# Last chunk's residual on TensorE, slots by bit masks, rows stored tile by tile, and the first w1 split during the last scores

## The edit

- The last chunk's x and side logits are no longer added by VectorE. Two products with the identity put them into the bank first, and the fold accumulates on top; ScalarE then copies x and the logits out of the bank. The four tiles use banks of their own, and VectorE turns and divides all four tiles before it takes any statistics.
- The small constant is added to the variance on GpSimd; the multiplication of the logits by the reciprocal deviation becomes the scale of ScalarE's exponential, one per tile.
- The slot of a token comes from one number: the count within the expert plus the expert's first slot (a further product in the same bank) plus 2^23, so that its low seven bits are the row and the rest the tile; a compare against the expert's limit replaces the three compares and six updates.
- The last chunk's rows are stored tile by tile as x is made, and mean, deviation and gate in one further store.
- The first expert's w1 is split in quarters within the last chunk's slots (4 to 6 on ScalarE, 7 to 16 on VectorE) in place of after it, and VectorE no longer waits for the gathers to be issued.
- Slots of some other steps move by one to three (scans, divisions, folds, routing of the earlier chunks).

```diff
-PLACE_AT = (63, 69, 79)
-SLOT_AT = (72, 74, 94)
+PLACE_AT = (61, 70, 80)
+SLOT_AT = (72, 75, 93)
...
+HIGH1_AT = (4, 4, 6, 6)
+LOW1_AT = (7, 9, 15, 16)
+ADD_AT = 23
...
+    for q in range(4):
+        at(3 * SLOTS + HIGH1_AT[q], 22, "high1", 3, q)
+        at(3 * SLOTS + LOW1_AT[q], 22, "low1", 3, q)
...
     steps = []
-    for i in range(1 + TT):
-        if i < TT:
-            steps += [("divide", c, (1, n, i)) for n in range(3)]
-        if i:
-            steps += [("fold", c, i - 1), ("std", c, i - 1)]
-    return steps + [("pick", c, i) for i in range(3)] + [("place", c, 0), ("slot", c, 0)]
+    for i in range(TT):
+        steps += [("divide", c, (1, n, i)) for n in range(3)]
+    for i in range(TT):
+        steps += [("fold", c, i), ("std", c, i)]
+    return steps + [("pick", c, 0), ("pick", c, 1), ("place", c, 0), ("slot", c, 0)]
...
             def store_rows(c):
-                sp.wait_ge(gate_made, c + 1)
                 sl = slice(c * TT, (c + 1) * TT)
-                sp.dma_start(rows_t[:, sl, :], xr[:, sl, :]).then_inc(l_rows, 16)
+                if c < NCH - 1:
+                    sp.wait_ge(gate_made, c + 1)
+                    sp.dma_start(rows_t[:, sl, :], xr[:, sl, :]).then_inc(l_rows, 16)
+                else:
+                    for t in range(TT):
+                        sp.wait_ge(x1_made, t + 1)
+                        sp.dma_start(rows_t[:, c * TT + t, 0:D], xr[:, c * TT + t, 0:D]).then_inc(l_rows, 16)
+                    sp.wait_ge(gate_made, c + 1)
+                    sp.dma_start(rows_t[:, sl, D:ROW], xr[:, sl, D:ROW]).then_inc(l_rows, 16)
 
                 sp.dma_start(out_t[:, sl, :], xr[:, sl, 0:D]).then_inc(l_out, 16)
...
                 first_, last_ = (0, TT) if t is None else (t, t + 1)
-                pool.wait_ge(var2_made, c * TT + last_)
+                pool.wait_ge(aggr_made, c * TT + last_)
                 sl = slice(c * TT + first_, c * TT + last_)
+                steps.up(p.tensor_scalar(var2[:, first_:last_], xr[:, sl, D + 1], EPS, None, ALU.add))
+                steps.settle()
                 p.tensor_tensor(xr[:, sl, D + 1], var2[:, first_:last_], neghalf[:, first_:last_], ALU.pow).then_inc(rstd_made, last_ - first_)
...
-            pool.wait_ge(l_rows, 16 * NCH)
+            pool.wait_ge(l_rows, 16 * (NCH + TT))
...
             gather(0)
-            pool.engine_nop().then_inc(gathers_issued, 1)
             gather(1)
...
+            def last_bank(t):
+                return a_bank[1] if t == 0 else small(("fold", NCH - 1, 1)) if t == 1 else st_bank[t - 2]
+
+            def last_add(t):
+
+                tt = (NCH - 1) * TT + t
+                if t == 0:
+                    pe.wait_ge(scan_read, TT * AU * NCH)
+                    pe.wait_ge(xb_made, NCH)
+                    pe.wait_ge(side_made, NCH)
+                if t == 1:
+                    open_small(("fold", NCH - 1, 1))
+                if t > 1:
+                    pe.wait_ge(exp_done, 2 * UN * NCH)
+                ps = last_bank(t)
+                mm(ps[:, 0:D], ident[:, :], xr[:, tt, 0:D], start=True, stop=False, skip_group_check=True)
+                mm(ps[:, D:D + E], ident[:, :], sides[:, tt, :], start=False, stop=False, skip_group_check=True)
+
             def fold(c, t):
 
-                pe.wait_ge(att_made, TT * (2 * c + 1) + t + 1)
                 if c == 0 and t == 0:
                     pe.wait_ge(small_act, act_count(("fuse", 0)))
-                ps = open_small(("fold", c, t))
+                if c == NCH - 1:
+                    ps = last_bank(t)
+                    if t == 0:
+                        last_add(1)
+                        last_add(2)
+                    if t == 2:
+                        last_add(3)
+                else:
+                    ps = open_small(("fold", c, t))
+                pe.wait_ge(att_made, TT * (2 * c + 1) + t + 1)
                 for k in range(KC):
-                    ins = mm(ps[:, 0:D + E], att[:, k, t * P:(t + 1) * P], wp_sb[:, k, :], start=(k == 0), stop=(k == KC - 1))
+                    ins = mm(ps[:, 0:D + E], att[:, k, t * P:(t + 1) * P], wp_sb[:, k, :], start=(k == 0 and c < NCH - 1), stop=(k == KC - 1),
+                             skip_group_check=True)
                 ins.then_inc(small_full, 1)
...
-                terms = [(trib, onehot[:, t0:t0 + TT, :], 0)]
+                terms = [(trib, onehot[:, t0:t0 + TT, :], 0), (onesb, ebase[:, :].unsqueeze(1).to_broadcast([P, TT, E]), 0)]
...
+            def first_high1(quarter):
+
+                if quarter == 0:
+                    act.wait_ge(l_w1[0], 16)
+                    act.wait_ge(st_full, 2 * UN * (NCH - 1))
+                fs = slice(quarter * (F // 4), (quarter + 1) * (F // 4))
+                ins = a.activation(w1_hi[0][:, :, fs], w1_sb[0][:, :, fs], ACT.Copy)
+                if quarter == 3:
+                    ins.then_inc(w1hi_made, 1)
...
+            def folded(c, t):
+                if t == 0:
+                    act.wait_ge(onehot_made, c)
+                act.wait_ge(small_full, job_at[("fold", c, t)] + 1)
+                ps = a_bank[1] if t == 0 else small(("fold", c, 1)) if t == 1 else st_bank[t - 2]
+                a.activation(xr[:, c * TT + t, 0:D], ps[:, 0:D], ACT.Copy).then_inc(x1_made, 1)
+                a.activation(lg[:, t, :], ps[:, D:D + E], ACT.Copy).then_inc(small_act, 1)
+
             def likely(c):
-                act.wait_ge(scaled_made, c + 1)
-                a.activation(lex[:, :, :], scaled[:, :, :], ACT.Exp).then_inc(lex_made, 1)
+                act.wait_ge(below_made, c + 1)
+                act.wait_ge(rstd_made, (c + 1) * TT)
+                for t in range(TT):
+                    ins = a.activation(lex[:, t, :], below[:, t, :], ACT.Exp, scale=xr[:, c * TT + t, D + 1:D + 2])
+                ins.then_inc(lex_made, 1)
...
                 if stage == "split":
-                    act.wait_ge(l_w1[0], 16)
                     act.wait_ge(l_w2[0], 16)
                     act.wait_ge(st_full, 2 * UN * NCH)
                     act.wait_ge(pv_done, 3 * 2 * NCH)
-                    a.activation(w1_hi[0][:, :, :], w1_sb[0][:, :, :], ACT.Copy).then_inc(w1hi_made, 1)
                     a.activation(w2_hi[0][:, :, :], w2_sb[0][:, :, :], ACT.Copy).then_inc(w2hi_made, 1)
...
+                tt = c * TT + t
+                if c == NCH - 1:
+                    dve.wait_ge(x1_made, t + 1)
+                    steps.up(v.bn_stats(stats1[:, t, :], xr[:, tt, 0:D]))
+                    steps.settle()
+                    v.bn_aggr(xr[:, tt, D:D + 2], stats1[:, t, :]).then_inc(aggr_made, 1)
+                    return
                 ps = full(("fold", c, t))
-                tt = c * TT + t
                 v.tensor_tensor(lg[:, t, :], ps[:, D:D + E], sides[:, tt, :], ALU.add)
                 v.tensor_tensor(xr[:, tt, 0:D], ps[:, 0:D], xr[:, tt, 0:D], ALU.add).then_inc(small_dve, 1)
                 dve.wait_ge(small_dve, dve_count(("fold", c, t)))
                 steps.up(v.bn_stats(stats1[:, t, :], xr[:, tt, 0:D]))
                 steps.settle()
-                steps.up(v.bn_aggr(xr[:, tt, D:D + 2], stats1[:, t, :]))
-
-            def std(c, t):
-
-                first_, last_ = (0, TT) if t is None else (t, t + 1)
-                steps.settle()
-                sl = slice(c * TT + first_, c * TT + last_)
-                v.tensor_scalar(var2[:, first_:last_], xr[:, sl, D + 1], EPS, None, ALU.add).then_inc(var2_made, last_ - first_)
+                v.bn_aggr(xr[:, tt, D:D + 2], stats1[:, t, :]).then_inc(aggr_made, 1)
...
-                    dve.wait_ge(rstd_made, (c + 1) * TT)
-                    v.tensor_tensor(scaled[:, :, :], below[:, :, :], xr[:, sl, D + 1].unsqueeze(2).to_broadcast([P, TT, E]),
-                                    ALU.mult).then_inc(scaled_made, 1)
...
             def place(c):
 
                 sl = slice(c * TT, (c + 1) * TT)
+                dve.wait_ge(onehot_made, c + 1)
+                steps.up(v.tensor_tensor(lims[:, :, :], onehot[:, sl, :], limit[:, :].unsqueeze(1).to_broadcast([P, TT, E]), ALU.mult))
+                steps.settle()
+                steps.up(v.tensor_reduce(last[:, :], lims[:, :, :], AX_X, ALU.add))
                 ps = full(("place", c, 0))
-                dve.wait_ge(onehot_made, c + 1)
-                v.tensor_tensor(cum[:, sl, :], ps[:, 0:TT * E].rearrange("p (t e) -> p t e", e=E), onehot[:, sl, :],
-                                ALU.mult).then_inc(small_dve, 1)
-                steps.up(v.tensor_tensor(ebs[:, sl, :], ebase[:, sl, :], onehot[:, sl, :], ALU.mult))
+                v.scalar_tensor_tensor(out=cum[:, sl, :], in0=ps[:, 0:TT * E].rearrange("p (t e) -> p t e", e=E), scalar=WHOLE,
+                                       in1=onehot[:, sl, :], op0=ALU.add, op1=ALU.mult).then_inc(small_dve, 1)
                 dve.wait_ge(small_dve, dve_count(("place", c, 0)))
-                steps.settle()
```

(113 more changed lines are left out.)

7 lines of the change are left out of this document (3 added, 4 removed).

## The computation

```python
# x (2, 1024, 256), context (2, 154, 256), 16 heads of 16; softmax1 has one extra zero logit
x = x + xattn(layernorm(x), context, mask) @ Wproj + bproj
# the mixture of experts: 2048 tokens, 8 experts, capacity C = 384
logits = layernorm(x).reshape(2048, 256) @ router_w.T
probs = softmax(logits)
chosen_e, chosen_p = argmax(probs), max(probs)
pos = cumsum(one_hot(chosen_e))[own expert] - 1        # place of a token within its expert
kept = pos < C
buf[chosen_e, pos] = x_flat * kept                     # x_flat: layernorm(x), rows of 256
h = gelu(einsum("ecd,edf->ecf", buf, w1) + b1)         # f = 1024
y = (einsum("ecf,efd->ecd", h, w2) + b2)[chosen_e, pos] * (chosen_p * kept)
out = x + y
```

## The kernel as it stood

| what | before |
|---|---|
| median of three runs | 328.98 us |
| the profiled execution's own time | 328.16 us |
| its span in the trace | 326.4 us |
| TensorE busy | 281.4 us, 86% |
| VectorE busy | 216.4 us, 66% |
| ScalarE busy | 177.0 us, 54% |
| GpSimd busy | 154.1 us, 47% |
| TensorE busy from 180 to 200 us | 4.21 of 20 us, granted clock 0.59 |
| TensorE busy from 240 to 280 us | 40.00 of 40 us, granted clock 1.00 |

### Its profile

The page is one execution under the profiler, slowest core; times in us unless marked ns, Lnnn a source line. Parts: engine busy times, 40 slices in busy tenths (PEclk is TensorE's granted clock), DMA queues, the critical chain, the costliest instruction groups (busy, mean ns, idle before and its releaser), DMA issues.

```text
span 326.4 us, 5514 instructions
## 1 busy us (share of the span) xinstructions
PE 281.4 (86%) x1813; PEld 196.5 (60%) x1826; DVE 216.4 (66%) x549; ACT 177.0 (54%) x313; POOL 154.1 (47%) x210
## 2 busy tenths in 40 slices
PE   1989799989999999997997304999999999999870
PEld 0646354444544445443533203999999999999860
DVE  3788176575997478876787855878575584656750
ACT  6443846544426642354546040789794796785740
POOL 6689981791023000100010227168988877745542
PEclk9999999999999999999999755799999999999996
DMA  7965086002640181003015444746476665711000
GB/s 246 267 155 114 10 197 251 1 2 71 137 93 1 43 240 45 2 1 134 3 53 196 140 138 96 276 157 209 143 228 219 196 201 163 208 24 38 4 19 13
DMA packets 31188, 38.63 MB, mean 118 GB/s; under 512 B 6531, under 2 KB 24471, under 8 KB 31153
## 3 DMA queue, kind: packets, MB, share of 16 engines
q1 hardware_dynamic: 28849, 33.05, 34.1%
q0 software_dynamic: 2304, 5.14, 6.1%
HBM read 24.93 MB, written 8.03 MB: 101 GB/s over the span
## 4 chain that ended last, share of the span: by engine, by line
PE 77%; DVE 9%; ACT 4%; issue 4%; DMA 2%; POOL 1%; POOLq 0%; DVEq 0%; ACTq 0%
PE bank L1178 16%; PE bank L1191 14%; PE bank L998 5%; PE bank L974 5%; PE bank L977 5%; PE bank L1001 4%; PE bank L1049 4%; PE bank L937 4%; PE bank L938 4%; PE bank L871 3%; PE bank L981 2%; PE bank L1157 2%; PE bank L861 2%; DMA rows<-xr 1%; DVE mx L1526 1%
## 5 line engine op out<-in xcount | busy, mean ns | idle before, releaser
L1309 ACT ACTIVATE pt<-bank 128x512 f32<-128x512 f32 x80 | 46.7, 596 | 46.2 <-PE bank L977 32.5
L1526 DVE TENSOR_REDUCE mx<-bank 128x4 f32<-128x512 f32 x64 | 41.9, 681 | 10.2 <-PE bank L938 9.7
L811 POOL TENSOR_TENSOR w_lo<-w_sb,w_hi 128x512 fp32r<-128x512 f32 x28 | 35.2, 1290 | 22.2 <-ACT w_hi L1440 22.2
L1433 ACT ACTIVATE h<-bank,b1T 128x256 f32<-128x256 f32 (+1 forms) x64 | 34.5, 539 | 20.3 <-PE bank L1178 18.8
L753 POOL TENSOR_TENSOR xr<-var,neghalf 128x1 f32<-128x1 f32 (+1 forms) x7 | 5.3, 756 | 79.1 <-DVE var L1584 79.1
L1191 PE MATMUL bank<-w_hi,h_hi 128*128 128x256 f32 x136 | 40.0, 294 | 0.4 <-DVE h_lo L1795 0.3
L1191 PE MATMUL bank<-w_lo,h_hi 128*128 128x256 f32 x136 | 38.4, 282 | 0.0
L1191 PE MATMUL bank<-w_hi,h_lo 128*128 128x256 f32 x136 | 38.3, 281 | 0.0
L977 PE MATMUL bank<-qs,ks_main 128*128 128x512 f32 x64 | 36.4, 583 | 1.9 <-issue 1.9
L1795 DVE TENSOR_TENSOR h_lo<-h,h_hi 128x256 fp32r<-128x256 f32 (+1 forms) x64 | 30.2, 487 | 7.7 <-ACT h_hi L1434 6.9
L938 PE MATMUL bank<-kd_hi,q_hi 128*128 128x512 f32 x64 | 35.2, 583 | 0.0
(11 more groups left out here) (202 smaller groups left out, 623.8 us busy)
## 6 DMA issues: line engine op xcount, KB each, us to landing
w_sb<-in_L_ffn_w_dram SPq DMA_DIRECT2D x16, 1024.0 KB, 5.7
qs<-q_hi SPq DMA_DIRECT2D x32, 128.0 KB, 2.4
rows<-xr SPq DMA_DIRECT2D x4, 520.0 KB, 3.3
xr<-in_x_dram SPq DMA_DIRECT2D x4, 512.0 KB, 5.2
qs<-q_lo SPq DMA_DIRECT2D x16, 128.0 KB, 2.4
out_dram<-xr SPq DMA_DIRECT2D x4, 512.0 KB, 4.2
ks_main<-k_dram SPq DMA_DIRECT2D x12, 64.0 KB, 2.2
wkv_sb<-in_L_xattn_Wkv_dram SPq DMA_DIRECT2D x1, 512.0 KB, 5.1
```

The source lines that it names most:

```text
L811: p.tensor_tensor(w2_lo[e % 2][:, fs, :], w2_sb[e % 2][:, fs, :], w2_hi[e % 2][:, fs, :].bitcast(F32), ALU.subtract).then_inc(w2lo_made, 1)
L1309: a.activation(pt[:, n % UN, :], st_bank[n % 2][:, :], ACT.Exp, scale=SCALE).then_inc(exp_done, 1)
L1433: a.activation(h32[:, f % HB, 0:width], h_bank[f % 4][:, 0:width], ACT.Gelu, bias=b_)
L1526: v.tensor_reduce(mx[:, t, 4 * u:4 * u + 4], scan_bank(c, n)[:, :].rearrange("p (h m) -> p h m", h=4), AX_X, ALU.max).then_inc(scan_read, 1)
```

## Forecast, written ahead of the run

The prediction took the stretch between the last attention sums and first expert, where engines take turns, as the bound: 3.7 + 0.5 - 0.7 = 3.5 us less, giving 325.5 us, range 323.2 to 328.2.

## Measured

Faster: a run takes 1.6% less time than it did.

The changed kernel takes 323.49 us (median of four runs, 322.33 to 325.01) against 329.37 us for the kernel before (median of four runs, 327.94 to 329.83). The ratio is 0.9841, with a 95% interval of 0.9813 to 0.9870: 5.9 us less. The two profiled executions differ by only 3.15 us: the one before is near the fastest of its kernel, the one after is the slowest of its kernel. Up to the first transposes of the experts the changed kernel is 5.32 us ahead; behind them it loses 2.2 us again, as the experiments show.

What follows compares the result with a forecast made beforehand.

Steps and rivals of the forecast that it cites:

- Two branches of nearly equal length: Between last scores and first expert: rows landed at 188.9, slots near 188.6; gathers need both, so both must shorten.
- The tail up to the gate: Rows branch: four divisions end about 181.0, last fold about 182.9, store at 186.4, including 0.3 us for ScalarE's copy.
- 3.7 us less: Rows branch before the gathers: remaining store takes 2.5 us instead of 4.07, landing at 188.9 against 192.61.
- 0.7 us: Last chunk's scores: 1.91 us of w1_hi on ScalarE, added with w1_lo on VectorE, shows in part, costing 0.7 us.
- 0.5 us: Between gathers and first normalisation: 1.29 us of w1_lo leaves, but gathers must land anyway, so 0.5 us less.
- The experts keep the gain: Experts behind the tail: limited by TensorE, so they keep the 3.5 us gained ahead of them.
- The rival for slower: Early w1 split stalls scores 1.91 us; third expert's early w1 load hits rows and gathers: 331 us; slower, chance 0.08.

## Afterwards

### Why the prediction was right, and which terms were off

The main cause of the measured 5.9 us is the shorter tail, the stretch between the last attention sums and the first expert. From the tail's start, where VectorE turns the first tile's attention sums, to the first transposes of expert rows it takes 19.56 us and not 24.34, so 4.78 us less. Undoing the parts in turn prices them: the identity products, with the divisions taken first, 1.80 us; the rows stored by tile and the slots by masks 2.16 us together (0.85 and 0.75 each alone); the early w1 split 0.37 us. Undone in this way they make 4.3 of the 4.78 us. In the 2.16 us a slow store counts: with both parts undone the 520 KB of rows landed in 4.43 us, with the store alone undone in 3.13, and in the kernel before in 4.07. The kernel with the adds put back on VectorE still reached its store of rows 0.64 us sooner than the kernel before: its last fold (the last tile's product with the output projection) took 1.16 us at full clock, not 1.92. The profiled executions keep only 3.15 of the 5.32 us by which the changed kernel reached the first expert sooner; the point on the experts below says where the rest went.

- **Direction and range.** The prediction was 325.5 us with a range of 323.2 to 328.2; measured 323.49 us. Faster was right; 3.5 us were forecast and 5.9 came. Of the difference 0.4 us is the kernel before, 328.98 us at the forecast and 329.37 beside the result. In the traces the first gather comes 4.41 us sooner behind the tail's start, the first transposes 0.37 sooner behind the gather and the tail 0.54 sooner: 5.32 us.
- **Two branches of nearly equal length,** the rows in DRAM and the table of slots, which both have to be ready for the first gather. Right: in the changed kernel the rows had landed 0.2 us before the table was ready. With the rows put back into one store the gathers waited for the rows again; with the old slot computation the table came 0.70 us later and the first transposes 0.75 us.
- **The tail up to the gate,** the chosen expert's probability, which is the last value of a row to be made. From the tail's start to the store that needs it 11.1 us were forecast and 10.94 measured, but two errors cancelled in it, so the agreement is luck. The last fold ended 6.55 us behind the tail's start and not 7.6: the four divisions took 5.34 us and not 5.7, and the last two folds took 2.06 us together, at full clock, where the last alone was forecast at 1.92 as before, when the granted clock fell to 0.50 during it. From that fold's end to the store it took 4.39 us and not the 3.5 forecast: GpSimd worked off four pairs of small steps one after another until 184.23, and then ScalarE's four small exponentials took 0.88 us where one of 0.23 us had stood. GpSimd and ScalarE, not VectorE, now set the gate. No run puts these two steps back.
- **"3.7 us less" up to the gathers.** Mis-sized. Counted from the tail's start the first gather came 4.41 us earlier (13.86 against 18.27), because the table was written from 187.54 on and not at the forecast 188.6, and the small store of mean, deviation and gate, issued at 185.72, landed in 1.8 us. The forecast's 2.5 us for it came from no measured row; in two of the kernels with parts undone it took 2.1 and 2.8 us and then held the first gather.
- **"0.7 us" lost by splitting w1 inside the scores.** Wrong: it cost nothing. The last chunk took 23.87 us with the split and 23.89 with the split put back behind it. The forecast read TensorE's 35.34 of 40 busy us as a sign that ScalarE's work must show; ScalarE was busy for only 19.76 of these 40 us, and the four quarters of the split, 2.29 us together, fitted in between the exponentials.
- **"0.5 us" gained because the low part of the first w1 is no longer made between the gathers and the first normalisation.** Right: 0.37 us, shown by putting the split back. Most of its 1.29 us had overlapped the landing of the gathered rows, which needs 4.70 us from the first gather's start.
- **The tail started 0.54 us earlier.** Not forecast, and not assigned to any edit: of two kernels that are the same as the changed one ahead of the tail, the one with the fourth expert's gathers early starts it at 174.78 as well, the one with the rows in one store at 175.56.
- **"The experts keep the gain".** Wrong in part. The lead was 5.3 us up to the second expert and 3.0 us behind the third in the profiled execution. GpSimd issues the fourth expert's gathers behind the first expert's scatters, one scatter took 5.28 us, and VectorE waits for those rows before it makes the third expert's low parts. The rows landed at 229.16 us, and the first normalisation of them then took 2.54 us and not about 0.4, while GpSimd was making the low parts of w2. With the gathers issued ahead of the scatters the lead stayed 5.3 us and the runs lay between 322.14 and 322.76 us, against 322.33 to 325.01. But there the scatter took only 1.45 us, and with the old order and a scatter of 3.06 us (the kernel with the w1 split late) a lead of 5.0 us was kept too. So the slow scatter and the late rows behind it are shown; that the order alone cures it is not.
- **The rival for slower** named the third expert's w1 load. It was in fact issued at 186.69 and not at 203.08, and the DMA engines ran at 309 GB/s from 188 to 192 us, yet the first transposes came sooner after the first gather than before (5.70 against 6.07 us). It did not take the gain back. With the w1 split late the load was issued only at 198.05, the DMA engines ran at 95 GB/s in the same stretch, and the first transposes still came no sooner after the first gather (6.06 us, with the low part of w1 made in between).

### What to carry to other kernels

In a tail where engines take turns, list for each branch the wait that ends last at the point where they meet, and shorten all branches that end within a microsecond of each other: here either of the two, put back alone, took back 0.75 to 0.85 us. Data that is final early can be stored as it is made, and only the small part that comes last waits for the last result. After the front of a queue gets faster, look one stage further: an in-order queue that carries both stores and the next loads can hold the loads behind a slow store and give part of the gain back. When late data is the suspect, look also at how long the first step behind it takes: here that step took six times its usual time.

### What the runs showed of the hardware

- The granted clock at the last fold differed between kernels whose TensorE was about equally busy around it. In the kernel before TensorE was busy for 1.16 of every 2 us from 176 to 182 us and for 0.58 of the next 2; then the granted clock fell from 1.00 to 0.50 (2.4 to 1.2 GHz), and the last fold, begun 8.1 us behind the tail's start, took 1.92 us. Stretches of the kernel before; columns: window, length, busy us of PE, PEld, DVE, ACT and POOL (instructions), granted clock, DMA share, GB/s:

```profile
180.00:182.00 2.00, 1.16 (x4) 0.68 (x4) 1.83 (x9) 0.00 (x0) 0.09 (x1) 1.00 1.09 372
182.00:184.00 2.00, 0.58 (x2) 0.50 (x3) 1.86 (x9) 0.00 (x0) 0.55 (x1) 0.92 0.34 107
184.00:186.00 2.00, 1.32 (x3) 0.46 (x2) 1.15 (x6) 0.00 (x0) 0.54 (x1) 0.50 0.04 8
```

  And these of the changed kernel:

```profile
180.00:182.00 2.00, 1.33 (x6) 0.68 (x4) 1.83 (x8) 0.91 (x4) 1.08 (x4) 1.00 1.07 369
182.00:184.00 2.00, 0.43 (x11) 0.34 (x11) 1.75 (x10) 0.00 (x0) 1.83 (x5) 1.00 0.93 296
184.00:186.00 2.00, 0.00 (x0) 0.00 (x0) 1.06 (x8) 1.67 (x5) 0.22 (x1) 0.74 0.00 0
```

  There the last two folds took 2.06 us together. It would be easy to credit the identity products for the clock, but the kernel with the adds back on VectorE has none of them, and its four folds, the last begun 7.7 us behind the tail's start, took 1.16 us each with the clock at 1.00 up to 186 us. From 176 to 184 us its TensorE was busy for 4.17 us, in the kernel before for 4.06. What made the clock fall during the last fold in the one and not in the other, these rows do not show. The Trainium skill's page "TensorE: Matmul & The Clock Gate", section "Part 1: The HAM clock gate (the "warmup" mystery)", says that the clock follows how busy TensorE has recently been, at one of two levels; on the two levels the trace agrees, with 1.00 and 0.50 in these rows (0.92 and 0.74 are stretches in which it changed); on what moves it, the nearly equal 4.17 and 4.06 us decide nothing.
- The eleventh indirect DMA that GpSimd issues was slow in seven of the eight traces, a scatter in each: 3.06 us (the kernel before, and those with the w1 split late or the adds on VectorE), 4.34 (those with the rows whole, the slots by compares, or both), 5.28 (the changed kernel), where its neighbours took about 1.0; with the gathers moved it is a gather, issued at 202.19, and took 1.50. The cause is not settled. The Trainium skill's page "SBUF — State Buffer", section "Who interferes with whom", says that a VectorE instruction can lock GpSimd out of the port pair that they share; by that rule alone the trace does not agree, because VectorE ran the same operations from 215.2 us in the changed kernel and in the one with the gathers moved, and the scatter that began at 215.97 to 215.99 took 5.28 us in the one and 1.45 us in the other.
- VectorE's normalisation of gathered rows (128x256, float32) took 0.41 us in the median of the changed kernel. GpSimd makes the low parts of w2 in runs of four (128x512, 1.3 us each). In all 20 places of the eight traces where a normalisation started with 0.48 us or more of such a run still to go, it ended 0.15 to 0.16 us behind the run: 2.54 us long in the changed kernel, 2.56 with the w1 split late, 0.64 with the fourth expert's gathers early.
- One store of 520 KB from the same place in the program took 3.13, 4.07 and 4.43 us to land in three kernels.
